# Fewer filling products, another order of first transfers, and one weight piece rounded after the scan instead of within it

### Which function is being tuned?

```python
x = x + tanh(g_xattn[0]) * L0_xattn(ctx_1024, layernorm(x))   # a state-space scan over ctx, gated by silu(z)
x = x + tanh(g_ffn[0]) * L0_ffn(layernorm(x))
x = x + tanh(g_xattn[1]) * L1_xattn(layernorm(x), ctx_1024)   # 16 heads, two softmaxes
x = x + tanh(g_ffn[1]) * L1_ffn(layernorm(x))                 # router over 8 experts, 2 shared

# L0_xattn: in-projection, causal conv of 4 taps, then 16 states
u = silu(conv(ctx @ in_proj_w.T) + conv_b)
dt_low, B, C = split(x_proj_w @ u)
dt = softplus(dt_proj_w @ dt_low + dt_proj_b)
state = state * exp(dt * A) + (dt * u) * B                    # A = -exp(A_log)
y = sum over states of state * C, + D * u

# L0_ffn: weights rounded to fp8 e4m3 first
wq = w.astype(float8_e4m3fn).astype(float32)
gate, up = silu((x @ wq_gate) * s_gate), (x @ wq_up) * s_up
out = ((gate * up) @ wq_down) * s_down
```

### What was edited?

Of the filling products of 256 columns two remain of five, of those of 128 columns two of one, and the four ahead of `u` go. The loads of `small` and `keys` move from ScalarE's queue to SyncE's, and `xz` and `keys` come ahead of `wkv`. `negA` is made behind the softplus terms. The last step of piece 0 on GpSimd moves from ahead of the diagonals to between states 9 and 10. Piece 2 is no longer rounded within the scan: its magnitudes are made after it, and on VectorE the pieces follow as 1, 2, then 3 and 4 behind `khat`, then 5; two PSUM banks of the gate-up blocks change places.

```diff
-V_PIECES = 2, 1, 3, 4, 5
+V_PIECES = 1, 2, 3, 4, 5
-MAG_BANK = {2: 5, 1: 7, 3: 5, 4: 7, 5: 5}
+MAG_BANK = {1: 7, 2: 5, 3: 7, 4: 5, 5: 7}
...
-        GU = 2, 6, 0, 4, 7, 5
+        GU = 2, 6, 0, 4, 5, 7
...
-            for name, dst, src in (("start", ...), gate_up(0), ("wkv", ...), ("wkvd", ...), ("xz", ...),
-                                   ("cons", ...), ("wq", ...), gate_up(1)):
+            for name, dst, src in (("start", ...), ("small", ...), gate_up(0), ("xz", ...),
+                                   ("keys", ...), ("wkv", ...), ("wkvd", ...), ("cons", ...), ("wq", ...), gate_up(1)):
# GpSimd
-                rounding_step(0, 2)
                 for i in range(3):
                     diagonals(i)
...
             def pieces():
+                yield T["scan"] + T["d"] * 9.2 + 1
+                rounding_step(0, 2)
                 yield T["scan"] + T["d"] * 12.2 + 1
                 rounding_step(6, 0)
# ScalarE
-                for name, dst, src in (("small", ...), ("dtw", ...), ("keys", ...)):
-                    a.dma_start(dst, src).then_inc(came[name], 16)
+                a.dma_start(dtws[:, :], dtw).then_inc(came["dtw"], 16)
...
-                a.activation(negA[:, :, :], al, ACT.Exp).then_inc(sem["act_const"], 1)
                 softplus_terms(0)
...
                 softplus_terms(1)
+                a.activation(negA[:, :, :], al, ACT.Exp).then_inc(sem["act_const"], 1)
...
-                a.wait_ge(sem["q_out_v"], 2)
-                magnitude(4)
+                a.wait_ge(sem["q_out_v"], 1)
+                magnitude(3)
...
-                a.wait_ge(sem["q_out_v"], 3)
-                magnitude(5)
+                a.wait_ge(sem["q_out_v"], 2)
+                magnitude(4)
...
                     if m == 1:
+                        a.wait_ge(sem["q_out_v"], 3)
+                        magnitude(5)
...
-                yield at(9.7)
-                a.wait_ge(sem["dbu0"], 2)
-                magnitude(2)
...
                 a.wait_ge(sem["kln"], 1)
-                magnitude(3)
+                magnitude(2)
# VectorE
                 rounded(1)
-                rounded(3)
+                rounded(2)
...
                 v.tensor_tensor(flat(khat[:, :, :]), ps[:, KB, :], flat(kr[:, :, :]), ALU.mult).then_inc(sem["khat"], 1)
+                rounded(3)
                 rounded(4)
...
-            def pieces():
-                yield T["scan"] + T["d"] * 11 + 0.1
-                rounded(2)
# TensorE
-                keep_up(7, 5, D)
-                keep_up(7, 1)
+                keep_up(7, 2, D)
+                keep_up(7, 2)
...
-                keep_up(7, 4)
                 pe.wait_ge(sem["setup"], 1)
...
                 pe.wait_ge(sem["ksq"], 1)
-                pe.wait_ge(sem["q_out_v"], 1)
                 pe.matmul(ps[:, KC, :], cBD, flat(ksq), start=True, stop=True).then_inc(sem["kvar"], 1)
```

More of the change, by code:

```diff
@@ L266, in magnitude_of @@
         def magnitude_of(piece):
-            return (0, 2, 6, 1, 3, 7, 8, 4, 5).index(piece) + 1
+            return (0, 6, 1, 2, 7, 8, 3, 4, 5).index(piece) + 1
         def out_of(piece):
@@ L314, in load @@
                 s.dma_start(dst, src).then_inc(came[name], 16)
-            for name, dst, src in (("start", st_in[:, :], start), gate_up(0), ("wkv", wkv[:, :], w_kv), ("wkvd", wkvd[:, :], w_kvd), ("xz", xzs[:, :, :], xz),
-                                   ("cons", con[:, :], cons), ("wq", wqT[:, :, :], w_q), gate_up(1)):
+            for name, dst, src in (("start", st_in[:, :], start), ("small", cst[:, :], small_c), gate_up(0), ("xz", xzs[:, :, :], xz),
+                                   ("keys", kin[:, :, :], keysT), ("wkv", wkv[:, :], w_kv), ("wkvd", wkvd[:, :], w_kvd), ("cons", con[:, :], cons), ("wq", wqT[:, :, :], w_q), gate_up(1)):
                 load(name, dst, src)
@@ L470, in main @@
                 yield 0
-                for name, dst, src in (("small", cst[:, :], small_c), ("dtw", dtws[:, :], dtw), ("keys", kin[:, :, :], keysT)):
-                    a.dma_start(dst, src).then_inc(came[name], 16)
+                a.dma_start(dtws[:, :], dtw).then_inc(came["dtw"], 16)
                 a.preload_act_table_set("silu_and_others")
@@ L486, in main @@
                 a.preload_act_table_set("natural_log_exp_and_others")
-                al = vec[:, V_AL:V_AL + 2 * NS].rearrange("p (a n) -> p a n", a=2)
-                a.activation(negA[:, :, :], al, ACT.Exp).then_inc(sem["act_const"], 1)
                 softplus_terms(0)
@@ L493, in main @@
                 softplus_terms(1)
+                al = vec[:, V_AL:V_AL + 2 * NS].rearrange("p (a n) -> p a n", a=2)
+                a.activation(negA[:, :, :], al, ACT.Exp).then_inc(sem["act_const"], 1)
                 a.activation(bTs[B0:BCROWS, 0:P], ps[B0:BCROWS, CPB, 0:P], ACT.Copy, scale=vec[B0:BCROWS, V_PAST:V_PAST + 1]).then_inc(sem["bT_sb"], 1)
@@ L912, in rounded @@
                 v.scalar_tensor_tensor(r, m, MAG_MIN, r, ALU.max, ALU.subtract).then_inc(sem["q_out_v"], 1)
-            def pieces():
-                yield T["scan"] + T["d"] * 11 + 0.1
-                rounded(2)
-            together(main(), pieces())
+            together(main())
         @block.tensor
```

### What does the profiler show before the change?

The page is one execution under the profiler, slowest core; times in us unless marked ns, Lnnn a source line. Parts: engine busy times, 40 slices in busy tenths (PEclk is TensorE's granted clock), DMA queues, the critical chain, the costliest instruction groups (busy, mean ns, idle before and its releaser), DMA issues.

```text
span 99.3 us, 1952 instructions; the slowest of 8 cores (98.8 to 99.5 us)
## 1 busy us (share of the span) xinstructions
PE 91.2 (92%) x722; PEld 75.8 (76%) x722; DVE 58.6 (59%) x119; ACT 60.6 (61%) x147; POOL 50.8 (51%) x68
## 2 busy tenths in 40 slices
PE   5999998899999999789999899867999999999980
PEld 4777776688988997578999899556998656777860
DVE  1008489999997999499942604792295584302110
ACT  0517998999999999659854337016856424415400
POOL 7100799998999859899999770810000200000000
PEclk9999999999999999999999999999999999999999
DMA  2979922699999999960000000000000000000001
GB/s 49 301 194 316 307 107 73 212 342 276 310 327 313 330 330 322 364 226 12 0 0 0 7 0 0 0 0 7 0 7 0 0 0 0 0 0 0 0 0 53
DMA packets 2936, 11.87 MB, mean 119 GB/s; under 512 B 344, under 2 KB 872, under 8 KB 2544
## 3 DMA queue, kind: packets, MB, share of 16 engines
q1 hardware_dynamic: 2624, 11.41, 36.4%
q10 hardware_dynamic: 304, 0.35, 1.1%
HBM read 11.62 MB, written 0.14 MB: 118 GB/s over the span
## 4 chain that ended last, share of the span: by engine, by line
PE 66%; POOL 17%; DVE 6%; issue 5%; ACT 3%; DVEq 0%; POOLq 0%
PE ps L1203 12%; PE ps L1191 6%; POOL diag L418 6%; PE ps L1044 6%; PE ps L925 5%; PE ps L1035 4%; PE ps L1137 4%; PE ps L1016 4%; POOL pb L375 4%; PE ps L1062 3%; PE ps L1125 2%; DVE mxf L822 2%; PE ps L1144 2%; POOL sp_m L364 2%; PE ps L1094 2%
## 5 line engine op out<-in xcount | busy, mean ns | idle before, releaser
L768 DVE TENSOR_TENSOR_SCAN hb<-dA,ps 128x512 f32<-128x512 f32 x15 | 17.5, 1208 | 1.2 <-PE ps L1016 0.6
L1016 PEld LDWEIGHTS ps<-diag,duT 128*128 128x128 f32 x96 | 12.2, 192 | 1.6 <-ACT duT L609 0.7
L605 ACT ACTIVATE dA<-dt_sb,negA 128x255 f32<-128x255 f32 x30 | 13.1, 500 | 0.2 <-DVE hb L768 0.2
L1203 PE MATMUL ps<-w13s,bT 128*128 128x352 f32 (+1 forms) x40 | 13.0, 465 | 0.0
L1016 PE MATMUL ps<-diag,duT 128*128 128x128 f32 x96 | 12.4, 276 | 0.5 <-ACT duT L609 0.5
L375 POOL TENSOR_TENSOR pb<-hb,csb 128x256 f32<-128x256 f32 x15 | 10.7, 734 | 1.5 <-DVE hb L768 1.4
L1203 PEld LDWEIGHTS ps<-w13s,bT 128*128 128x128 f32 x40 | 7.2, 190 | 3.6 <-DVE xmean L899 0.5
L339 POOL TENSOR_SCALAR mags<-mags 128x512 f32<-128x512 f32 x4 | 6.0, 1488 | 7.6 <-ACT mags L638 7.6
L1035 PE MATMUL ps<-pb,cst 128*128 128x256 f32 x32 | 9.4, 387 | 0.0
L589 ACT ACTIVATE raw_gu<-ps,r 128x176 f32<-128x176 f32 x10 | 4.1, 407 | 7.9 <-PE ps L1203 7.9
L876 DVE SCALAR_TENSOR_TENSOR csb<-ps,rt,raw_gu 128x176 f32<-128x176 f32 x8 | 3.1, 398 | 7.3 <-ACT raw_gu L589 7.3
(11 more groups left out here) (232 smaller groups left out, 200.3 us busy)
## 6 DMA issues: line engine op xcount, KB each, us to landing
w13s<-in_w SPq DMA_DIRECT2D x2, 1764.0 KB, 18.5
w2s<-in_w SPq DMA_DIRECT2D x1, 1792.0 KB, 25.1
raw_gu<-in_w_gu SPq DMA_DIRECT2D x3, 512.0 KB, 9.1
raw_dn<-in_w_dn SPq DMA_DIRECT2D x1, 768.0 KB, 10.7
csb<-c_rows SPq DMA_DIRECT2D x1, 704.0 KB, 7.6
wo<-in_w_o SPq DMA_DIRECT2D x1, 512.0 KB, 11.6
con<-in_cons SPq DMA_DIRECT2D x1, 406.0 KB, 9.2
csb<-c_rows SPq DMA_DIRECT2D x1, 320.0 KB, 5.7
```

The lines of the kernel that those rows point to most:

```text
L605: a.activation(dA[:, n % 3, e, 1:L], dt_sb[:, e, 1:L], ACT.Exp, scale=negA[:, e, n:n + 1]).then_inc(sem["dA"], 1)
L768: v.tensor_tensor_scan(flat(hb[:, n % 3]), flat(dA[:, n % 3]), ps[:, input_bank(n), :], 0.0, ALU.mult, ALU.add).then_inc(sem["h"], 1)
L1016: mm = pe.matmul(to, duT[:, t, e * P:e * P + P], diag[:, t, DIAG.index(n), :], start=True, stop=True)
L1203: mm = pe.matmul(ps[:, GB[g % NG], 0:w], bT[:, k, :], w13s[:, k, o:o + w], start=(k == 0), stop=(k == K2 - 1))
```

### How fast was the old version?

| | before |
|---|---|
| median of 3 runs | 102.69 us (101.63 to 103.36) |
| profiled execution, its own time | 101.39 us |
| its span on the slowest core | 99.5 us (cores 98.8 to 99.5) |
| busy PE / ACT / DVE / POOL | 91.4 / 60.7 / 58.6 / 50.8 us |
| granted TensorE clock, all cores | 0.999 to 1.000 |
| chain of waits, PE / POOL / DMA / DVE / ACT | 66 / 8 / 7 / 7 / 5% |

### What happened to the run time?

The kernel now needs 2.1% more time.

The kernel after took 103.69 us in the median of 4 runs (103.08 to 104.25), the kernel before beside it 102.25 us: a ratio of 1.0211, 95% interval 1.0165 to 1.0258. It is slower, by about 2%, and above the range of the forecast. The profiled execution took 104.12 us, its slowest core 102.3 us.

What follows compares the result with a forecast made beforehand. The prediction saw separate limits: TensorE's filling products in the head, TensorE back to back in the scan, the wait for piece 5 in the FFN. -1.5 + 0.6 = -0.9 us gave 101.8 us, range 100.6 to 102.9.

Steps and rivals of the forecast that it cites:

- The head's gain of 1.5 us: Head: with fewer filling products the input projection starts about 2.1 us earlier, of which 1.5 us comes through.
- The strongest way to the other side: Head: TensorE stays slow through projections of dt, B and C, no head gain, FFN wait stays: 103.3 us; slower had 0.06.
- The copy of the C rows by some tenths longer: Head: C rows leave 1.5 to 1.7 us earlier, but their 1.39 us may grow by some tenths behind draining transfers.
- The broadcast of the C rows as what the scan waits for: Head to scan: GpSimd's products wait for the 6.04 us broadcast, whose end moves by 1.3 to 1.6 us.
- GpSimd's and VectorE's rounding out of the way, at no gain: Scan: GpSimd's 1.27 us moves between two states, VectorE's 1.4 us leaves; no gain, as TensorE runs back to back.
- 0.6 us of waiting for the last gate-up piece: FFN: piece 5 is ready at 51.1 us, TensorE's sixth block at about 50.5, so it waits some 0.6 us.

### Why was the prediction wrong?

The main cause of the loss is that with fewer filling products TensorE stayed at half its pace through the head on some of the eight cores, and the slowest core sets the time. With the new, fewer fillers as the only change to the kernel before, the time was 103.95 us, a ratio of 1.0255 (1.0196 to 1.0313); with the old fillers put back into the kernel after, its ratio fell from 1.0211 to 1.0115 (1.0066 to 1.0165). The weight piece whose rounding moved behind the scan is enough to account for what stays: moved alone, it gave 1.0151 (1.0071 to 1.0232). The two do not add up to the measured 1.0211, and no kernel had the change with this piece alone put back, so their shares in it are known only in this way.

- **The head's gain of 1.5 us.** This is the step that failed. It was right that the input projection would start near 4 us instead of 6, but the sum took it that TensorE would then become fast within the head on every core, as it did before. On four of the eight cores that held: the scan ended 1.1 to 2.4 us earlier than on the same core before, 1.7 on average, and the spans of the two fastest were 98.4 and 98.5 us, against at least 98.8 before. On the other four the four products that make the folded dt weight took 2.07 us instead of 1.13, the eight of that weight with `u` 3.62 instead of 1.9, and on the slowest core the C rows left 1.16 us, and the scan ended 0.8 us, later than on the slowest core before. The sum was made for one core, while the time is that of the unluckiest of eight. In the four executions of the kernel after, the mean of all core spans was 100.1 us and the median of the slowest 101.9; in nine executions of the kernel before, 99.0 and 99.7.
- **The strongest way to the other side** was named as just this, TensorE staying slow through the projections of dt, B and C, with 103.3 us; measured were 103.69. The mechanism was right, except that it had the slow head gain nothing where it lost 0.8 us; its chance of 0.06 was too low, as the prediction says nothing of its having to strike only one of eight cores. The Trainium skill, in "TensorE: Matmul & The Clock Gate", Part 1, says that the gate sets the rate by how busy the engine has recently been, and names half rate and full rate as its two states. The paces here agree with the two states: four records of the same products took 2.07 us on four cores and 1.12 to 1.13 us on the other four.
- **The copy of the C rows by some tenths longer.** It was undersized where the head was fast: 3.1 us from its issue to the next one on the core that sent it first (at 11.76 us), against 1.4 us before, and 1.9 to 2.6 us on the three others. The DMA engines were busy for 0.99 and 0.69 of the two microseconds from 11 us on (0.07 at 14 us, when the same core sent its rows before), which fits the head's loads still being in the way; no run isolated it. On the slow cores it was 1.4 us again, so it did not set the end.
- **The broadcast of the C rows as what the scan waits for.** This was read from the slowest core and held on few. Before, it is on that core's chain alone; on the other seven the chain runs through GpSimd's rounding and its diagonals (16.48 to 20.99 us on core 0) straight into its products. After, it is on the chain of the slowest core, with a slow head, and on no other. On the fast heads it took 3.7 to 4.1 us from issue, against 4.6 to 6.0 before, and landed before the diagonals were done.
- **GpSimd's and VectorE's rounding out of the way, at no gain.** Right for VectorE: with the piece moved alone, the scan ended at 41.64 us on core 0, against 41.65. GpSimd's step of 1.27 us did lie on the chain of seven cores before; moved together with the order of the loads and `negA`, it gave 1.003 (0.9984 to 1.0075) all the same. It may be worth more with a fast head: seven fast heads under the fewer fillers alone had the scan end 0.6 to 1.4 us earlier than before, the four of the kernel after 1.1 to 2.4. No run isolated it.
- **0.6 us of waiting for the last gate-up piece.** Right as a term: 0.49 us on every core of the profiled execution of every kernel in which the rounding was moved. But that move alone cost 1.5% (1.0071 to 1.0232), about three times as much. The term left out is TensorE's clock in the attention: 19 of 32 compared cores had a mean granted clock of 0.983 or less, against 19 of 72 before, and such a fall costs 0.9 us (13.9 us from VectorE's first maxima of the softmax to the attention's end instead of 13.0), a double one 2.0 us. A delay of 0.43 us at the same place, with TensorE busy, gave 36 of 88 and a ratio of 1.005 (1.0005 to 1.0094); the fewer fillers alone, with an earlier attention, gave 14 of 32. So a shift to either side went with more such cores, and why moving the piece cost more than the busy delay is not settled.

The slowest core of the profiled execution was 2.8 us longer than the slowest before: 0.8 at the scan's end, 0.5 in the FFN, and 1.5 in the last store, whose landing took 3.3 us instead of 1.7. No run isolated the store; the longer landing appears only in the two kernels with the fewer fillers and nothing put in for those taken out. Without its share the slowest core would have been another with a slow head, at 101.5 us, so the store adds to the loss but does not replace its main cause.

### What carries over to other kernels?

A filling product ahead of the first real work is not idle time to be cut: here, with two microseconds of zeros taken away, which feed nothing, TensorE stayed at half pace through the head on some cores and not on others. On several cores the time is the slowest core's, so a change that makes the outcome of each core uncertain can lose even if half of the cores gain; look at the list of the cores and at the same rows on the fastest and on the slowest one. A wait of half a microsecond can cost more than itself where a sparse stretch of TensorE's work behind it shifts, so compare the clock of that stretch over many executions and not in one.

### What did the runs show of the hardware?

- The granted clock of the profile did not show the slow head. On the slowest core of the kernel after, whose eight products of `wc` with `u` take 3.62 us instead of 1.9, it reads 1.00 all through (the column in front of the last two):

```profile
7.50:10.00 2.50, 2.50 (x7) 1.56 (x6) 1.38 (x4) 1.81 (x5) 0.22 (x1) 1.00 1.02 323
10.00:12.50 2.50, 2.50 (x7) 1.97 (x6) 0.00 (x0) 1.50 (x2) 2.42 (x2) 1.00 0.92 312
```

  The mean time of one record tells it, 0.45 us against 0.24. The Trainium skill, in "TensorE: Matmul & The Clock Gate", Part 1, "Seeing it yourself", warns that the events of the clock gate in a trace have been "observed to be unreliable"; this trace agrees for the head, while in the attention the column and the durations go together.
- The moment at which TensorE became fast differed from core to core although all ran the same products from 1.18 us on: in the kernel after within the input projection, between 3.9 and 5.9 us, on four cores, and only beyond 13 us on the four others. A late load can bring it about too: with the old fillers, one core that waited 1.67 us for `dtws` behind a fast projection (1.13 us) then took 2.08 us for four records instead of 1.14, and 16.89 us to reach B and C. Yet cores that waited 0.78 and 0.95 us at the projection were fast right behind it. What decides it is not shown by any run here.
- The last store of 128 KB took 2.7 to 3.4 us on six of the eight cores of the kernel after (1.7 us on cores 1 and 4) and 2.6 to 3.3 us on three of the eight with the new fillers alone. On all cores of the other six profiled kernels it took 1.7 to 1.9 us. It is not explained.
